# A two-layer graph-attention kernel: the first layer's epilogue moves from GpSimd to VectorE and ScalarE, and the casting transfers are spread over the turns

### What is the reference?

```python
h = jnp.maximum(_layernorm(x, axis=-1), 0.0)
x = x + _L0_gnn_ref(h, adj, L0_gnn_beta)      # layer 0
h = jnp.maximum(_layernorm(x, axis=-1), 0.0)
x = x + _L1_gnn_ref(h, adj, ...)              # layer 1

def _L0_gnn_ref(x, adj, beta):                # x here is h
    norm2 = jnp.linalg.norm(x, axis=1, keepdims=True)
    cos = beta * (x @ x.T) / (norm2 @ norm2.T + EPS)
    P = jax.nn.softmax(cos + (1.0 - adj) * NEG, axis=1)
    return P @ x
# layer 1 begins with another layer norm of h and h @ ff0_w[i].T for its two heads
```

### What was edited?

GpSimd's 128x512 operations leave the epilogue of blocks 1 to 15. VectorE adds the scaled sums to x (`add_rows0`, four instructions after `no_keys0`); GpSimd makes only the factors of a norm, four small operations on 128x4 (`factors0`); ScalarE applies each norm in four instructions, one after a chosen pair (`hidden`, `hidden_norm`). The second row statistics come two turns after the first (before: one), the transposes after turn 5 (before: turn 4), the product's rows in turns 6 and 7. Each of the four casting pieces has a semaphore of its own, is issued once the weights of turn 0, 2, 4 or 6 are finished, and the mask's loads wait only for their own piece. The store of the source scores to HBM and the waits for it are gone.

```diff
+            def cast_in_turn(b, j):
+                turn = j * (NQ // CPC) + 1
+                pool.wait_ge(cast_in[j], b * 16)
+                pool.wait_ge(p_made, b * (NT // 2) + turn * PAIRS)
+                cast_part(b + 1, j)
...
             def epilogue0(n, blk, ahead):
...
-                chain(pool.tensor_tensor(ta0[:], oc[:, 0:TPB, 0:D], bc(rl[:, 0:TPB], TPB), ALU.mult))
-                pool.wait_ge(x_blk_in, n * 16)
-                link(pool.tensor_tensor(xb[:], ta0[:], xb[:], ALU.add), x1_done, n, True)
+                def factors0(count):
+                    pool.wait_ge(es2_done, count)
+                    chain(pool.tensor_tensor(ever[:], es2[:, :, 1], eps_t[:, 0:TPB], ALU.add))
+                    chain(pool.tensor_tensor(erstd[:], ever[:], neg_half[:, 0:TPB], ALU.pow))
+                    chain(pool.tensor_tensor(emean[:], es2[:, :, 0], erstd[:], ALU.mult))
+                    pool.tensor_tensor(eshift[:], emean[:], neg_one[:], ALU.mult).then_inc(shift0_done, 1)
+                wait_here(pool, x1_done, n)
                 pool.dma_start(x1_t[...], two(xb[:])).then_inc(x1_out, 16)
                 if ahead:
-                    cast_part(n + 1, 0)
-                pool.wait_ge(es2_done, n * (2 * TPB) - TPB)
-                inverse_deviations()
-                chain(pool.tensor_tensor(ta0[:], xb[:], bc(es2[:, 0:TPB, 0], TPB), ALU.subtract))
-                chain(pool.tensor_tensor(tb0[:], ta0[:], bc(erstd[:, 0:TPB], TPB), ALU.mult), True)
-                link(pool.tensor_scalar(hb[:], tb0[:], 0.0, None, ALU.max), h1_done, n, True)
+                    cast_in_turn(n, 0)
+                factors0(n * (2 * TPB) - TPB)
+                if ahead:
+                    cast_in_turn(n, 1)
+                wait_here(pool, h1_done, n)
                 pool.dma_start(h1_t[...], two(hb[:])).then_inc(h1_out, 16)
+                factors0(n * (2 * TPB))
...
+            def hidden(n, t):                      # ScalarE
+                if t == 0:
+                    act.wait_ge(shift0_done, 2 * n - 1)
...
+                ins = act.activation(hb[:, t, :], xb[:, t, :], ACT.Relu, bias=eshift[:, t:t + 1],
+                                     scale=erstd[:, t:t + 1])
...
+            # hidden_norm(n, t): the same from hb to tb0 with Identity, after shift0_done >= 2 * n
...
+                turn0(b, 1)
+                turn0(b, 2, beside={2: lambda: hidden(b, 0), 3: lambda: hidden(b, 1)})
+                turn0(b, 3, beside={0: lambda: hidden(b, 2), 1: lambda: hidden(b, 3)})
+                turn0(b, 4, beside={2: lambda: hidden_norm(b, 0), 3: lambda: hidden_norm(b, 1)})
+                turn0(b, 5, beside={0: lambda: hidden_norm(b, 2), 1: lambda: hidden_norm(b, 3)})
+                turn0(b, 6, beside={1: lambda: ep0_norm(b), 3: lambda: next_rows(b)})
...
+            def add_rows0(n):                      # VectorE
+                dve.wait_ge(rl_done, n)
+                dve.wait_ge(x_blk_in, n * 16)
+                for t in range(TPB):
+                    ins = dve.scalar_tensor_tensor(out=xb[:, t, :], in0=oc[:, t, 0:D], scalar=rl[:, t:t + 1],
+                                                   in1=xb[:, t, :], op0=ALU.mult, op1=ALU.add)
+                ins.then_inc(x1_done, 1)
...
                 no_keys0(b)
-                for i, (lo, hi) in enumerate(SEGS):
...
+                add_rows0(b)
+                turn0(b, 1)
+                stats_x1(b)
+                repeat(dve, 2, 4, lambda q: turn0(b, q))
+                stats_h1(b)
+                repeat(dve, 4, NQ, lambda q: turn0(b, q))
```

More of the change, by code:

```diff
@@ L36 @@
 DOWN = 1.0 - 2.0 ** -11
-SEGS = [(1, 2), (2, 3), (3, 5), (5, 6), (6, 7), (7, 8)]
-ROWS_AT = {3: (0, 1), 4: (2, 3)}
 def adj_prenorm_two_layers(nc, x, adj, beta, ff0_w, ff1_w, attn_w, g1, b1, g2, b2, out):
@@ L74, in adj_prenorm_two_layers @@
     HALF = TPB1 // 2
-    EP0 = 8
-    assert PRING == EBUF == UNR1 == UNR // 2 and D == P and K == 2 and N % BLK == 0 and SEGS[-1][1] == NQ
+    EP0 = 6
+    assert PRING == EBUF == UNR1 == UNR // 2 and D == P and K == 2 and N % BLK == 0
     x_t = x.rearrange("(c p s) d -> p c (s d)", p=P, s=2)
@@ L85, in adj_prenorm_two_layers @@
     h1_d = nc.dram_tensor("h1_scratch", [N, D], F32, kind="Internal").ap()
-    a_d = nc.dram_tensor("src_scratch", [NB * P, TPB, K], F32, kind="Internal").ap()
     w_d = nc.dram_tensor("weight_scratch", [K * NT // 2, 2 * P], F32, kind="Internal").ap()
@@ L169, in adj_prenorm_two_layers @@
         hb = sb("hb", [P, TPB, D])
-        ta0 = sb("ta0", [P, TPB, D])
         tb0 = sb("tb0", [P, TPB, D])
@@ L175, in adj_prenorm_two_layers @@
         erstd = sb("erstd", [P, TPB])
+        emean = sb("emean", [P, TPB])
+        neg_one = sb("neg_one", [P, TPB])
+        eshift = sb("eshift", [P, TPB])
         rl1 = sb("rl1", [P, KT])
@@ L252, in adj_prenorm_two_layers @@
         beta_neg, beta_ready = sem("beta_neg"), sem("beta_ready")
-        cast_in = sem("cast_in")
+        cast_in = [sem(f"cast_in{j}") for j in range(CPC)]
         cast_first = [sem(f"cast_first{j}") for j in range(CPC)]
@@ L273, in adj_prenorm_two_layers @@
         x_blk_in, x1_done, h1_done = sem("x_blk_in"), sem("x1_done"), sem("h1_done")
-        ep_chain = sem("ep_chain")
+        ep_chain, shift0_done = sem("ep_chain"), sem("shift0_done")
         es6_done, es2_done = sem("es6_done"), sem("es2_done")
@@ L277, in adj_prenorm_two_layers @@
         h_mm, h_cp = sem("h_mm"), sem("h_cp")
-        x1_out, h1_out, a_out = sem("x1_out"), sem("h1_out"), sem("a_out")
+        x1_out, h1_out = sem("x1_out"), sem("h1_out")
         bm_done, bm_T, bmx_done, bdiag_done, bmax_mm, bmax_done = (
@@ L389, in _ @@
             with sp.Fori(1, NB) as b:
[L390 to L394, removed]
+                for j in range(CPC):
+                    with sp.Fori(j * (NQ // CPC), (j + 1) * (NQ // CPC)) as q:
+                        sp.wait_ge(cast_in[j], b * 16)
+                        sp.wait_ge(mask_in, (b * NQ + q) * 16)
+                        sp.wait_ge(pw_made, (b * NQ + q - MBUF + 1) * PAIRS)
+                        load_mask(b, q)
             sp.wait_ge(own_set, (NB - 1) * 16)
@@ L421, in cast_part @@
                 pool.dma_start(mask_bytes[ds(blk * BLK, BLK), cols], adj[ds(blk * BLK, BLK), cols])\
[L422 to L426, removed]
+                    .then_inc(cast_first[j] if isinstance(blk, int) and blk == 0 else cast_in[j], 16)
+            def cast_in_turn(b, j):
[3 more added lines that the diff above has]
+                cast_part(b + 1, j)
             pool.memset(ident[:], 0.0).then_inc(ident_set, 1)
@@ L436, in _ @@
             pool.memset(neg_half1[:], -0.5).then_inc(const_set, 1)
+            pool.memset(neg_one[:], -1.0).then_inc(const_set, 1)
             pool.wait_ge(ident_set, 1)
@@ L439, in _ @@
                                pattern=[[-1, P]], channel_multiplier=1).then_inc(ident_set, 1)
-            pool.wait_ge(const_set, 8)
+            pool.wait_ge(const_set, 9)
             def link(ins, s, value, carry=False):
@@ L472, in _ @@
                 pool.wait_ge(x_in[c], 16)
-            cast_rows(0)
+            for j in range(CPC):
+                cast_part(0, j)
             for c in range(NCH):
@@ L479, in _, with chain @@
                 pool.wait_ge(cast_first[j], 16)
-            cast_rows(1)
+            for j in range(CPC):
+                if j:
+                    pool.wait_ge(p_made, j * (NQ // CPC) * PAIRS)
+                cast_part(1, j)
             def epilogue0(n, blk, ahead):
                 steps = [0]
-                def chain(ins, carry=False):
+                def chain(ins):
                     steps[0] += 1
[L488 to L496, removed]
-                chain(pool.tensor_tensor(ta0[:], oc[:, 0:TPB, 0:D], bc(rl[:, 0:TPB], TPB), ALU.mult))
-                pool.wait_ge(x_blk_in, n * 16)
-                link(pool.tensor_tensor(xb[:], ta0[:], xb[:], ALU.add), x1_done, n, True)
+                    link(ins, ep_chain, (n - 1) * EP0 + steps[0])
+                def factors0(count):
[5 more added lines that the diff above has]
+                wait_here(pool, x1_done, n)
@@ L508, in epilogue0 @@
+                factors0(n * (2 * TPB) - TPB)
+                if ahead:
+                    cast_in_turn(n, 1)
+                wait_here(pool, h1_done, n)
                 pool.dma_start(h1_t[:, ds(blk * (TPB // 2), TPB // 2), :], two(hb[:])).then_inc(h1_out, 16)
+                factors0(n * (2 * TPB))
                 if ahead:
[L510 to L523, removed]
+                    cast_in_turn(n, 2)
@@ L524, in epilogue0 @@
+                    cast_in_turn(n, 3)
                 assert steps[0] == EP0
@@ L529, in inverse_deviations @@
                     pool.wait_ge(es2_done, n * (2 * TPB) - (2 - step) * TPB)
-                    link(pool.tensor_tensor(ever[:, 0:TPB], es2[:, 0:TPB, 1], eps_t[:, 0:TPB], ALU.add), last_var,
```

(41 more changed lines are left out.)

### What does the profiler show before the change?

One profiled execution on the slowest core, in us unless ns is written; L12 is line 12 of the kernel. 1 busy time (PEld: TensorE's weight loads), 2 busy tenths in 40 slices (PEclk: granted clock), 3 DMA queues, 4 the chain that ended last, 5 costly groups with the idle time before them and its releaser, 6 DMA issues.

```text
span 3073.1 us, 96064 instructions
## 1 busy us (share of the span) xinstructions
PE 2925.2 (95%) x40717; PEld 2514.7 (82%) x40717; DVE 2740.5 (89%) x2778; ACT 1488.9 (48%) x2194; POOL 518.0 (17%) x467
## 2 busy tenths in 40 slices
PE   3999999999999999999959999999999999999997
PEld 3766777666777666777659999999999999999997
DVE  5899889999889999889969999989899998989886
ACT  6777777777777777777752130311103021120311
POOL 7033222333222333222310000000000000000000
PEclk9999999999999999999979999999999999999998
DMA  8877768877778877778322222323222222322441
GB/s 135 105 86 103 97 97 101 107 108 98 96 101 97 107 107 96 99 102 101 68 70 48 62 56 62 69 56 69 52 58 70 56 69 53 70 52 62 91 98 42
DMA packets 634657, 251.72 MB, mean 82 GB/s; under 512 B 578576, under 2 KB 595472, under 8 KB 634400
## 3 DMA queue, kind: packets, MB, share of 16 engines
q0 software_dynamic: 41376, 92.41, 25.9%
q1 hardware_dynamic: 571776, 147.10, 24.1%
q10 hardware_dynamic: 21248, 8.40, 1.4%
HBM read 293.87 MB, written 79.83 MB: 122 GB/s over the span
## 4 chain that ended last, share of the span: by engine, by line
PE 73%; DVE 15%; DMA 4%; issue 4%; ACT 3%; POOL 2%; SPq 0%; DVEq 0%; ACTq 0%; POOLq 0%
PE acc L1231 40%; PE acc L1216 13%; PE acc L1202 12%; DVE ep_sb L898 7%; DVE ep_sb L908 6%; PE acc L1361 5%; DMA m_sb<-mask_scratch 2%; DMA mask_scratch<-in_adj_dram 2%; ACT ep_sb L675 1%; PE aux L1271 1%; PE aux L1292 1%; DVE ep_sb L1092 0%; DVE es L857 0%; DVE oc L918 0%; POOL v L466 0%
## 5 line engine op out<-in xcount | busy, mean ns | idle before, releaser
L1231 PE MATMUL acc<-v,ep_sb 128*128 (+1 forms) x21504 | 1239.6, 220 | 14.0 <-issue 14.0
L1231 PEld LDWEIGHTS acc<-v,ep_sb 128*128 128x128 f16 x21504 | 1237.6, 98 | 14.7 <-issue 14.4
L1022 DVE SCALAR_TENSOR_TENSOR ep_sb<-v_raw,xT_hi,m_sb 128x1024 f32<-128x1024 f32 x896 | 1100.2, 1283 | 87.1 <-PE acc L1231 83.0
L1216 PEld LDWEIGHTS acc<-v_raw,ep_sb 128*128 128x128 f16 x12288 | 737.5, 98 | 193.3 <-issue 62.5
L1216 PE MATMUL acc<-v_raw,ep_sb 128*128 128x129 f16 (+1 forms) x12288 | 794.4, 220 | 39.2 <-DVE ep_sb L898 38.5
L908 DVE TENSOR_TENSOR ep_sb<-ep_sb,m_sb 128x1024 f32<-128x1024 f32 x512 | 672.3, 1313 | 128.1 <-ACT ep_sb L675 124.7
L675 ACT ACTIVATE ep_sb<-acc,beta_n,beta_s 128x1024 f32<-128x1024 f32 x512 | 617.1, 1205 | 251.2 <-PE acc L1202 222.2
L898 DVE TENSOR_TENSOR ep_sb<-ep_sb 128x1024 f16<-128x1024 f32 x512 | 661.9, 1293 | 0.0
L683 ACT CAST ep_sb<-ep_sb 128x1024 f16<-128x1024 f32 x512 | 530.6, 1036 | 73.1 <-DVE ep_sb L908 68.1
L1202 PE MATMUL acc<-xT_hi,xT_lo 128*128 128x512 f16 x1024 | 388.1, 379 | 0.0
L1202 PE MATMUL acc<-xT_lo,xT_hi 128*128 128x512 f16 x1024 | 387.8, 379 | 0.0
(11 more groups left out here) (158 smaller groups left out, 1313.9 us busy)
## 6 DMA issues: line engine op xcount, KB each, us to landing
mask_scratch<-in_adj_dram POOLq DMA_DIRECT2D x64, 1024.0 KB, 15.4
v_raw<-weight_scratch POOLq DMA_DIRECT2D x8, 1024.0 KB, 7.1
m_sb<-mask_scratch SPq DMA_TRANSPOSE x272, 4.2
v<-in_x_dram SPq DMA_DIRECT2D x8, 512.0 KB, 6.4
xb<-in_x_dram ACTq DMA_DIRECT2D x16, 256.0 KB, 7.6
x_scratch<-xb POOLq DMA_DIRECT2D x16, 256.0 KB, 2.7
h_scratch<-hb POOLq DMA_DIRECT2D x16, 256.0 KB, 3.3
xT_hi<-h_scratch POOLq DMA_DIRECT2D x8, 512.0 KB, 5.1
```

The source lines that it names most:

```text
L1022: ins = dve.scalar_tensor_tensor(out=p1[:, u, k, :], in0=w_pair[b % 2][:, k, :], scalar=c_pair[:, k, ds(jt, 1)], in1=mask_at(q, u), op0=AL ...
L1216: ins = pe.matmul(acc0(t), tile_columns(p_16[:, r, wh, s * BLK:(s + 1) * BLK], t), v0[:, ds((q * UNR + u) * (2 * VP) + vh * VP, VW)], star ...
L1231: ins = pe.matmul(acc1(i), p1_half[:, u, k, t * P:(t + 1) * P, 1 - wh], v1_16[:, ds(jt * 2 * HW + (2 * k + vh) * VP, VW)], start=(first an ...
```

### What were the times without the change?

| what | before |
|---|---|
| median of the timed runs | 3075.26 us |
| the profiled execution, its span | 3074.62 us, 3073.1 us |
| TensorE busy | 2925.2 us (95%) |
| VectorE busy | 2740.5 us (89%) |
| ScalarE busy | 1488.9 us (48%) |
| GpSimd busy | 518.0 us (17%) |

### What was expected?

VectorE, slowed by GpSimd, was taken to set the end for some 25 us a block. 3.3 us off less 1.4 us added gives 1.9, taken as 2.2 with catching up; 15 x 2.2 = 33 us, so 3042 us, between 3020 and 3067.

### Did it help?

The kernel now needs 1.5% less time.

The kernel after takes 3028.8 us (median of 4 runs, 3026.1 to 3031.47), against 3074.98 us for the kernel before in the same comparison: 46.2 us less, a ratio of 0.9845 (95% interval 0.9829 to 0.986). Divided by the 15 blocks that have an epilogue beside them, that is 3.1 us a block.

What follows compares the result with a forecast made beforehand.

Steps and rivals of the forecast that it cites:

- the four instructions of 1.98 to 2.22 us: VectorE instructions in the block looked at, 1.22 us in the first block; taken as slowed by GpSimd's 128x512 operations beside them.
- some 25 us: Stretch after the sums are read in the block looked at, where VectorE was said to set the end.
- 2.2 us a block: Forecast gain in blocks 1 to 15: net 1.9 us on the path plus a little for VectorE catching up; 33 us.
- the end of the slowing: In VectorE's stretch after the sums, removing GpSimd's large operations takes off 8.16 - 4 x 1.22 = 3.3 us.
- catching up: Slowed VectorE instructions elsewhere are hidden, but an earlier VectorE gives back a little: 2.2 instead of 1.9 us a block.
- the add on VectorE: Four VectorE instructions added in the stretch after the sums, costing about 4 x 0.35 = 1.4 us a block.
- The casts were given nothing: Spread casts, like the dropped store, end no wait seen in the steady part, so no gain was counted.
- The way to the other side: ScalarE's two waits a block for GpSimd's factors cost TensorE 1.6 us each: 48 us, 3090 us; chance of slower 0.09.

### Why was the prediction mostly right, and which two terms were off?

**Main cause: VectorE was slowed by GpSimd, and the change ends that.** With nothing but GpSimd's seven large instructions of a block cut to 8 of 128 columns, the kernel before fell from 3075.05 to 3015.26 us. With two instructions of the old size, whose results nobody uses, put on GpSimd in the kernel after, it went from 3028.8 to 3080.42 us. The forecast named this cause from the four instructions of 1.98 to 2.22 us, and it was right. The Trainium skill states the rule in "SBUF — State Buffer", section "Who interferes with whom": a VectorE instruction with two inputs in SBUF contends with a GpSimd instruction that reads SBUF. The trace agrees: 1.22 us became 2.06 to 2.29 us beside six 128x512 instructions of GpSimd, and 1.62 us beside a seventh, which has one input tensor. It was not the waiting for GpSimd's results: in the kernel before no other engine waits for GpSimd from 300 to 1470 us.

**Where it acts.** The forecast read from the chain of waits of the kernel before that VectorE sets the end for some 25 us after the sums are read, which is so (450.50 to 475.09 us). In the kernel after, VectorE does so for some 7 us and TensorE has the rest of the block; TensorE's waits for VectorE went from seven to one in the blocks looked at.

**The size: 2.2 us a block were forecast, 3.1 were measured.** Two terms missed, both to the same side. The first is the end of the slowing. It was put at 3.6 us a block: 3.3 us for four slowed instructions in those 25 us, and 0.3 us of catching up for the others, which were taken as hidden. It measured 59.8/15 = 4.0 us. The four were sized too small, for the forecast took whole durations of 1.22 us off lengths in the chain of waits, which end where the next instruction begins. An instruction that is not slowed has 1.14 us there, so the four, 8.16 us together, are 8.16 - 4 x 1.14 = 3.6 us too long. And the others are not all hidden: in the chain of waits of the kernel before, from 447 to 540 us, VectorE comes back after the 25 us, with one of the slowed instructions (484.46).

```profile
459.67 1.14 DVE ep_sb L898
...
484.46 1.34 DVE ep_sb L908
...
486.44 1.22 DVE ep_sb L898
```

With only the first two of GpSimd's seven cut, the time fell by 27 to 29 us, all of what they cost VectorE; the other five had the remaining 31 us or so of their 57 us. Which of the five TensorE feels was not tried one by one. The second term is the add on VectorE, put at 4 x 0.35 = 1.4 us, again whole durations. The four overlap and take 1.14 us, and the change falls short of the kernel with the seven cut by 13.5/15 = 0.9 us a block, add and everything else together. Of the 0.9 us a block by which the forecast was short, the slowing is 0.4 us and the add 0.5 us.

**The casts were given nothing.** That suited the sum, for in the kernel before they ended no wait, and the kernel with the seven cut gained its 59.8 us with the old casts. But the forecast did not ask what the spread casts keep from happening, so this term came out right by luck. The old schedule had 2.75 us to spare at the block's edge, and the new order would have used it up: with the casts put back as before, the kernel took 3169.48 us, and 3118.08 us when, besides, the last piece no longer waited for the product's first row. Without the new schedule of the casts this change would have made the kernel slower.

**The way to the other side did not come.** It was that ScalarE, which works in order, would wait twice a block for GpSimd's four small operations. In the waits of the kernel after from 300 to 1470 us ScalarE waits for TensorE (167.9 us) and VectorE (10.3 us), and not for GpSimd. In one block the factors are done at 461.10 us (the last operation starts at 460.04 us and takes 1.06 us) and ScalarE begins with them at 461.52 us. The margin is 0.4 us, and 0.4 us again at the second norm (482.50 and 482.90 us), so this was closer than the outcome tells.

### What carries over to other kernels?

Look for instructions of one engine that take two lengths, and lay the other engine's timeline beside the long ones: the price of moving work off GpSimd was read from VectorE's rows, not from GpSimd's. A slowed instruction counts as long as the slowed engine is behind, which may last far beyond the stretch where the slowing is. Before a block is shortened or its order changed, find what comes just in time at its edge; a transfer that ends no wait may have 3 us to spare.

### What did the runs show of the hardware that was not expected?

In the kernel after with two GpSimd instructions of 128x512 put beside the new add, one wait of TensorE of 2.34 us cost more than its length: TensorE's granted clock fell, to a mean of 0.76 from 461 to 468 us, and matmuls of 0.38 us took 0.63 us. The seven waits of 0.17 to 0.73 us in the kernel before left the clock at 1.00. So two GpSimd instructions of that size cost 51.6 us in the new order, 1.74 us of added waiting and about 1.7 us of slow matmuls a block, and 27 to 29 us in the old one, where taking them out of the kernel before was worth that much.

A GpSimd instruction on 128x1 took 9.05 us. The first row is in the timeline of the kernel after, from 440 to 530 us, the second in that of the kernel after with two GpSimd instructions put beside the add, from 440 to 550 us:

```profile
446.19 9.05 POOL L345 TENSOR_TENSOR carrier<-ones 128x1 f32<-128x1 f32 x1 [20.77 <-DVE xb L938]
...
459.10 1.05 POOL L347 TENSOR_TENSOR carrier<-ones 128x1 f32<-128x1 f32 x1 [0.82 <-DVE xb L953]
```

The first lasted as long as VectorE ran eight two-input instructions without a gap (446.02 to 455.10 us) and ended as the row statistics began. That would fit a GpSimd that is held up by VectorE, but the second took 1.05 us while VectorE ran six such instructions without a gap (458.88 to 465.77 us), so the cause stays open; it was not tried. It is off the path in the kernel after, and delays a store and a cast by some 8 us. In the two kernels with the old casts it takes 8.98 to 8.99 us ahead of the first piece of each block seen; whether that is part of their loss stays open.
